# The order of calls on four compute engines after the gating stage of a fused linear-attention and expert-attention layer

### Which function is being tuned?

```python
xn = layernorm(x)
# linear attention, causal, per head
q, k = elu(xn @ Wq + bq) + 1, elu(xn @ Wk + bk) + 1;  v = xn @ Wv + bv
s_t = sum_{u<=t} k_u v_u^T;  z_t = sum_{u<=t} k_u
lin = (q_t s_t) / (q_t z_t + 1e-6) @ Wo + bo
# expert attention
logits = normalize(xn) @ normalize(sim_matrix) - sigmoid(gates)
rw = softmax over the experts with logits > 0 (the best two where none is)
Q, K, V = (sum_e rw[t, e] * (xn @ proj[e]) for proj in (q_proj, k_proj, v_proj))
attn = softmax(causal(Q K^T / 8)) @ V
ffn = sum_e rw[t, e] * (attn @ o_proj[e])
out = x + lin + ffn
```

### Which lines change?

No instruction is added, taken away or altered; the lists of the four engines are reordered past the gating stage, and one wait of `la_before` is set anew (2 * (NT - 1) in place of 2 * (NT - 1) - 1 + i // 2, for i = 0 and 2). On ACT the `elu_exp` and `elu_relu` calls go ahead of `w3_high(2)` and `w3_high(3)`. On DVE `elu(0)` goes ahead of `y_add(0, 0)`, `elu(1)` ahead of `y_add(0, 3)`, and `place_k` and `group_q` to earlier places. On PE `k_to_tokens` goes from behind `y(1, 0)` to behind `y(0, 3)`, `tile_states` two blocks forward, `weights_transpose` from behind `y(1, 7)` to behind `y(1, 5)`, and the first two `linear_scores` from behind `y(2, 1)` to around `y(1, 6)`. `soft_scores(2)` goes from ahead of `la_before(0)` to behind `probs_transpose(1)`. On ACT `soft_exp(2)` goes behind `q_high(3)` and `k_high_part(3)`.

```diff
--- before.py
+++ after.py
@@ -446,23 +446,23 @@
             w3_low(2)
             w3_low(3)
             y_add(0, 0)
+            v_low()
             y_add(0, 1)
-            v_low()
+            y_add(0, 2)
+            add_carry(1)
+            y_add(0, 3)
+            y_sum_s(0)
             residual()
-            y_add(0, 2)
-            y_add(0, 3)
-            add_carry(1)
             y_add(1, 0)
-            y_sum_s(0)
             y_add(1, 1)
             y_add(1, 2)
             y_sum_s(1)
-            eo_low()
-            add_carry(2)
             y_add(2, 0)
             y_add(2, 1)
             y_add(2, 2)
             y_sum_s(2)
+            add_carry(2)
+            eo_low()
             y_add(3, 0)
             y_add(3, 1)
             y_add(3, 2)
@@ -616,61 +616,61 @@
             w3_high(0)
             w3_high(1)
             gate_exp()
-            w3_high(2)
-            w3_high(3)
             elu_exp(0)
             elu_relu(0)
+            w3_high(2)
             elu_exp(1)
+            elu_relu(1)
+            w3_high(3)
             y_scale(0, 1)
             y_scale(0, 2)
-            elu_relu(1)
+            v_high()
             y_scale(0, 4)
             y_scale(0, 5)
-            v_high()
+            k_tokens_high()
             y_scale(0, 7)
-            k_tokens_high()
+            place_k(0)
             y_scale(1, 1)
-            place_k(0)
+            group_q(0)
+            place_k(1)
+            group_q(1)
             y_scale(1, 3)
-            group_q(0)
-            group_q(1)
+            keep_weights()
             y_scale(1, 5)
-            place_k(1)
             spread_v(2, 0)
+            y_scale(1, 7)
+            eo_high()
+            y_scale(2, 1)
+            y_scale(2, 3)
             spread_v(2, 1)
+            spread_v(2, 2)
+            q_high(0)
+            k_high_part(0)
+            y_scale(2, 5)
             cast_masks()
-            spread_v(2, 2)
-            y_scale(1, 7)
-            keep_weights()
             spread_v(2, 3)
-            y_scale(2, 1)
-            eo_high()
-            y_scale(2, 3)
-            y_scale(2, 5)
-            q_high(0)
+            k_high_part(1)
+            q_high(1)
             spread_v(3, 0)
+            spread_v(3, 1)
             y_scale(2, 7)
-            k_high_part(0)
-            q_high(1)
-            spread_v(3, 1)
             spread_v(3, 2)
             y_scale(3, 1)
+            spread_v(3, 3)
+            y_scale(3, 3)
             soft_exp(0)
-            spread_v(3, 3)
-            k_high_part(1)
-            y_scale(3, 3)
             k_high_part(2)
             probs_out(0)
-            soft_exp(1)
             q_high(2)
             y_scale(3, 5)
             y_scale(3, 7)
+            soft_exp(1)
+            probs_out(1)
             mixed_high(0, 0)
-            probs_out(1)
+            mixed_high(0, 1)
+            q_high(3)
+            k_high_part(3)
             soft_exp(2)
-            mixed_high(0, 1)
-            k_high_part(3)
-            q_high(3)
             mixed_high(1, 0)
             mixed_high(1, 1)
             probs_out(2)
@@ -1024,69 +1024,69 @@
             total_weight()
             invert_total()
             routing_weights()
+            elu(0)
             y_add(0, 0)
             values()
+            elu(1)
+            group_q(2)
             y_add(0, 3)
-            elu(0)
-            elu(1)
+            place_k(2)
+            place_k(3)
             y_add(0, 6)
-            group_q(2)
+            k_tokens_low()
             y_add(1, 0)
             y_sum_v(0)
-            k_tokens_low()
             y_add(1, 2)
+            mask_totals()
+            group_q(3)
             y_add(1, 4)
-            mask_totals()
-            place_k(2)
+            mask_scores(0)
+            y_finish(0)
             y_add(1, 6)
-            group_q(3)
-            place_k(3)
+            mask_scores(1)
             y_add(2, 0)
             y_sum_v(1)
-            mask_scores(0)
-            mask_scores(1)
-            y_add(2, 2)
             mask_prefix(0)
             mask_prefix(1)
-            y_finish(0)
+            y_add(2, 2)
+            y_finish(1)
             y_add(2, 4)
+            q_low(0)
+            k_low_part(0)
             mask_scores(2)
-            y_finish(1)
             y_add(2, 6)
-            q_low(0)
+            q_low(1)
+            k_low_part(1)
             y_sum_v(2)
             mask_prefix(2)
-            k_low_part(0)
+            y_add(3, 0)
             mask_scores(3)
-            y_add(3, 0)
-            q_low(1)
+            y_finish(2)
             row_max(0)
-            y_finish(2)
+            y_add(3, 2)
             mask_prefix(3)
-            k_low_part(1)
-            y_add(3, 2)
+            k_low_part(2)
+            y_add(3, 4)
             row_max(1)
-            y_add(3, 4)
-            k_low_part(2)
             q_low(2)
             y_add(3, 6)
             mix(0, 0)
             mix(0, 1)
+            la_guard(0)
             y_sum_v(3)
-            la_guard(0)
+            la_inverse(0)
             row_max(2)
-            la_inverse(0)
             y_finish(3)
             mix(1, 0)
             mix(1, 1)
             q_low(3)
+            la_guard(1)
             k_low_part(3)
-            la_guard(1)
+            la_inverse(1)
             la_values(0)
-            la_inverse(1)
+            invert_sums(0, 3)
+            la_values(1)
             row_max(3)
-            la_values(1)
-            invert_sums(0, 3)
             mix(2, 0)
             invert_sums(3, 4)
             mix(2, 1)
@@ -1243,7 +1243,7 @@
                 o = la_place(i)
                 if i % 2 == 0:
 
-                    pe.wait_ge(qk_low_ready, 2 * (NT - 1) - 1 + i // 2)
+                    pe.wait_ge(qk_low_ready, 2 * (NT - 1))
                 if i == 0:
                     pe.wait_ge(prefix_masked, NT)
                 if i == 1:
@@ -1374,72 +1374,72 @@
             gate_logits()
             project(0)
             project(1)
+            project(2)
             y(0, 0)
-            project(2)
             y(0, 1)
             y(0, 2)
             y(0, 3)
+            k_to_tokens()
             y(0, 4)
             y(0, 5)
             y(0, 6)
             y(0, 7)
             y(1, 0)
-            k_to_tokens()
             y(1, 1)
             y(1, 2)
+            tile_states()
             y(1, 3)
             y(1, 4)
-            tile_states()
             y(1, 5)
+            weights_transpose()
+            linear_scores(0)
             y(1, 6)
+            linear_scores(1)
             y(1, 7)
-            weights_transpose()
             y(2, 0)
             y(2, 1)
-            linear_scores(0)
-            linear_scores(1)
-            y(2, 2)
             chunk_states(0)
             chunk_states(1)
+            y(2, 2)
+            q_transpose(0)
             y(2, 3)
             y(2, 4)
-            linear_scores(2)
             k_transpose(0)
             y(2, 5)
+            linear_scores(2)
             y(2, 6)
-            q_transpose(0)
+            q_transpose(1)
+            k_transpose(1)
             y(2, 7)
             chunk_states(2)
+            y(3, 0)
             linear_scores(3)
-            q_transpose(1)
-            y(3, 0)
+            y(3, 1)
             soft_scores(0)
-            y(3, 1)
-            k_transpose(1)
-            chunk_states(3)
             y(3, 2)
             y(3, 3)
+            k_transpose(2)
+            chunk_states(3)
+            q_transpose(2)
             y(3, 4)
+            y(3, 5)
+            probs_transpose(0)
             soft_scores(1)
-            k_transpose(2)
-            q_transpose(2)
-            probs_transpose(0)
-            y(3, 5)
             y(3, 6)
             attend(0)
             y(3, 7)
-            soft_scores(2)
             la_before(0)
             la_within(0)
             la_before(1)
             la_within(1)
             probs_transpose(1)
+            soft_scores(2)
             la_before(2)
             la_within(2)
             attend(1)
-            la_before(3)
             q_transpose(3)
             k_transpose(3)
+            la_before(3)
             la_within(3)
             add_pairs(0, 0)
             probs_transpose(2)
```

### What does the profiler show before the change?

One profiled execution on the slowest core, in us unless ns is written; L12 is line 12 of the kernel. 1 busy time (PEld: TensorE's weight loads), 2 busy tenths in 40 slices (PEclk: granted clock), 3 DMA queues, 4 the chain that ended last, 5 costly groups with the idle time before them and its releaser, 6 DMA issues.

```text
span 62.3 us, 1564 instructions; the slowest of 8 cores (60.4 to 62.3 us)
## 1 busy us (share of the span) xinstructions
PE 53.8 (86%) x575; PEld 38.8 (62%) x575; DVE 48.0 (77%) x142; ACT 37.7 (61%) x93; POOL 42.2 (68%) x46
## 2 busy tenths in 40 slices
PE   4965799999399999749999999999959999999920
PEld 4943564275136565149578595666848789999910
DVE  2939976965859999997989999999397888438620
ACT  2510346589999999999332948888527566930000
POOL 6927983999769999998899573064994595391000
PEclk9999755559999999999999999999999999999998
DMA  0626999971020010001019799997000000000041
GB/s 0 179 66 159 294 241 298 327 319 45 13 45 12 15 21 0 0 0 26 0 46 130 110 280 207 220 208 146 21 0 0 0 11 0 0 0 0 0 126 42
DMA packets 4374, 5.62 MB, mean 90 GB/s; under 512 B 1408, under 2 KB 2560, under 8 KB 4368
## 3 DMA queue, kind: packets, MB, share of 16 engines
q1 hardware_dynamic: 4224, 5.43, 36.7%
q10 hardware_dynamic: 144, 0.10, 0.5%
HBM read 5.09 MB, written 0.29 MB: 86 GB/s over the span
## 4 chain that ended last, share of the span: by engine, by line
PE 31%; DMA 29%; ACT 20%; DVE 7%; issue 4%; SPq 3%; DVEq 0%
DMA rw_spread<-rw_rows 21%; ACT y_tmp L576 7%; PE out_ps L1349 7%; DMA x<-x_in 5%; PE g_ps L1335 4%; SPq L338 3%; PE g_ps L1359 3%; DMA rw_rows<-rw_t 3%; PE g_ps L1110 2%; ACT elu_e L514 2%; PE g_ps L1112 2%; PE g_ps L1328 2%; PE g_ps L1111 2%; ACT elu_r L518 2%; ACT acc_s L576 2%
## 5 line engine op out<-in xcount | busy, mean ns | idle before, releaser
L396 POOL TENSOR_TENSOR acc_s<-acc_s,y_tmp 128x384 f32<-128x384 f32 x13 | 13.4, 1027 | 6.5 <-ACT y_tmp L576 6.1
L1110 PE MATMUL y_ps<-w_hi,xt_hi 128*128 128x384 f16 x32 | 10.7, 335 | 1.4 <-ACT acc_s L576 1.0
L576 ACT ACTIVATE y_tmp<-y_ps,rw 128x192 f32<-128x192 f32 x26 | 9.6, 439 | 3.6 <-PE y_ps L1112 3.5
L1112 PE MATMUL y_ps<-w_hi,xt_lo 128*128 128x384 f16 x32 | 10.6, 332 | 0.0
L1111 PE MATMUL y_ps<-w_lo,xt_hi 128*128 128x384 f16 x32 | 10.6, 332 | 0.0
L421 POOL TENSOR_TENSOR mixed_lo<-mixed,mixed_hi 128x512 f16<-128x512 f32 x6 | 7.0, 1182 | 3.4 <-ACT mixed_hi L598 3.4
L894 DVE SCALAR_TENSOR_TENSOR acc_v<-y_ps,rw,acc_v 128x192 f32<-128x192 f32 x22 | 8.0, 407 | 0.8 <-PE y_ps L1112 0.8
L386 POOL TENSOR_TENSOR w_lo<-stage,w_hi 128x768 f16<-128x768 f32 x4 | 6.4, 1640 | 1.2 <-ACT w_hi L498 1.2
L940 DVE TENSOR_TENSOR mixed<-rw_spread,g_ps 128x512 f32<-128x512 f32 (+1 forms) x10 | 5.4, 574 | 2.0 <-DMA rw_spread<-rw_rows 1.0
L1110 PEld LDWEIGHTS y_ps<-w_hi,xt_hi 128*128 128x128 f16 x32 | 3.1, 97 | 5.2 <-ACT acc_s L576 1.7
L1122 PE MATMUL y_ps<-warm_bf 128*32 128x128 bf16 x48 | 4.9, 284 | 0.9 <-POOL warm_bf L353 0.9
(11 more groups left out here) (180 smaller groups left out, 148.0 us busy)
## 6 DMA issues: line engine op xcount, KB each, us to landing
rw_spread<-rw_rows SPq DMA_DIRECT2D x4, 512.0 KB, 10.6
stage<-w_in SPq DMA_DIRECT2D x4, 384.0 KB, 8.7
out_pack<-out_pack_in SPq DMA_DIRECT2D x1, 776.0 KB, 11.0
x<-x_in SPq DMA_DIRECT2D x2, 128.0 KB, 3.4
lin_pack<-lin_pack_in SPq DMA_DIRECT2D x1, 256.0 KB, 5.9
out<-out_sb SPq DMA_DIRECT2D x1, 192.0 KB, 2.0
v_blocks<-v_ones SPq DMA_DIRECT2D x8, 18.0 KB, 1.9
gate_pack<-gate_pack_in ACTq DMA_DIRECT2D x1, 99.0 KB, 3.1
```

What stands on the lines that cost most here:

```text
L396: g.tensor_tensor(acc_s[:, i, :, :], acc_s[:, i, :, :], y_tmp[:, count % TMP, :, :], ALU.add)\
L576: a_.activation(dst, bank[:, u * W3:(u + 1) * W3], ACT.Copy, scale=rw[:, i, 2 * p + u:2 * p + u + 1]).then_inc(y_read["S"], 1)
L1110: t_.matmul(dst, lh, rh, start=True, stop=False)
L1112: last = t_.matmul(dst, ll, rh, start=False, stop=True)
```

### How fast was the old version?

| | before |
|---|---|
| time, median of 3 runs | 64.29 us (64.2 to 65.1) |
| profiled execution: its time | 64.14 us |
| span of its slowest core (core 4); all cores | 62.3 us; 60.4 to 62.3 us |
| granted TensorE clock, mean: core 4; others | 0.940; 0.972 to 1.000 |
| PE busy | 53.8 us (86%) |
| DVE busy | 48.0 us (77%) |
| POOL busy | 42.2 us (68%) |
| ACT busy | 37.7 us (61%) |

### What did the forecast say?

Past the gating stage PE and DVE were taken to bound the kernel together, so only their idle time could be won: 0.7 + 0.66 = 1.36 us, with the tail evened out, giving 62.9 us, range 61.8 to 64.2 us.

### Faster or slower?

The kernel now needs 0.7% more time.

The changed kernel takes 64.94 us (median of 37 executions), the kernel before 64.62 us on the same chips; the ratio is 1.007, with a 95% interval of 1.0046 to 1.0094. It is slower by some 0.45 us, where 62.9 us was forecast. (Executions in which one die ran at a lower clock are left out of the ratios, not of the medians.)

What follows compares the result with a forecast made beforehand.

Steps and rivals of the forecast that it cites:

- 0.7 us won at the linear scores: PE's 1.01 us gap before the linear scores, from DVE's late place_k: some 0.7 us won, k_places being ready.
- 0.66 us at the wait for the broadcast routing weights: PE's 0.66 us gap before probs_transpose(1), at 45 us, was to go, with the transfers ending ahead of mix(0, 0).
- DVE's early gaps: DVE's idle times of 0.77 and 0.63 us early on: elu work put first removes both, about 1.4 us won.
- wait for group_q(3): A new wait of about 0.3 us expected around the linear scores, leaving some 0.7 of the 1.01 us won.
- PE's first gap, ahead of y(0, 4): PE's 1.05 us gap, from ACT's elu calls; k_to_tokens would now wait for k_t there, so nothing was counted.
- The stretch from y(2, 3) to la_before(0): PE's work between the linear scores and the late transposes: the forecast sum has no gain or loss for it.
- The broadcast of the routing weights: Weights reach rw_t about 3.5 us sooner than at 28.1 us; transfers, 13.21 us for the last, end near 41.5 us.
- The tail: End of PE's list, same work: soft_exp(2) may hold probs_transpose(2) for 0.1 to 0.3 us, about what smaller gaps give back.
- The way to a slower kernel that the forecast named: PE stalls at k_to_tokens, tile_states and weights_transpose for DVE: 2.5 us of waits against 1.4 won, 65.5 us; chance over 2% slower 0.07.

### Why was the forecast wrong?

The forecast was 62.9 us against 64.3 us, from 0.7 us won at the linear scores and 0.66 us at the wait for the broadcast routing weights. The kernel came out 0.7% slower.

**Main cause: PE waits anew for DVE at two places, worth some 0.9 and 0.6 us, more than the change won.** The larger one: the new order puts DVE's elu(1) and group_q(2) beside POOL's last w3_low call (the low halves of the last quarter of the expert weights) and the y_add behind it, and the two engines hold each other up. The two DVE calls together take 2.4 to 3.1 us over the eight cores with the change, against 1.5 to 1.9 us before. With that POOL call cut to a stub they take 1.1 to 1.3 us, and the changed kernel falls from 64.94 to 63.51 us, below the kernel before. The same cut in the kernel before is worth only about 0.5 us, so some 0.9 us of the 1.4 (roughly 0.3 to 1.6 by the intervals) belongs to the new order. The other is PE's wait for y_finish(2) at k_transpose(2), below: with it taken away the changed kernel took 64.23 us, level with the kernel before (ratio 0.998). The two were not taken away together.

The Trainium skill, "SBUF — State Buffer", section "Who interferes with whom", says that DVE and GpSimd share one pair of ports as an exclusive lock. By it a DVE instruction with two SBUF inputs contends with a GpSimd instruction that reads SBUF, a copy can too in some modes, and while one has the ports the other "fully blocks". The traces agree in the main: on core 0 elu(1) reads elu_e and elu_r, both in SBUF, and ends 0.54 us behind the POOL call that began before it; group_q(2), a copy from SBUF to SBUF, ends 0.27 us behind the next one. That is a little less than the 0.68 and 0.42 us that they take without a POOL call beside them. `values` and `y_add`, with an input in PSUM, keep their 0.68 and 0.74 us.

**0.7 us won by y(2, 3), from DVE's early gaps and the scores: the step that failed.** The gaps of 0.77 and 0.63 us did vanish, but the forecast added nothing to the lengths of DVE's calls. They filled the gaps, and the calls behind them came late. y_add(0, 3), behind elu(1) and group_q(2), freed PE's bank late (a wait of 0.93 us at y(0, 6) on five cores, of 0.28 us on the other three, which waited longer for k_t), and y_add(0, 6), behind both place_k calls (1.86 us), the next one (0.8 us at y(1, 1)). PE came to y(1, 1) at 21.26 us instead of 19.79, of which 0.47 us were there at y(0, 3) already. The wait for k_places before the scores did go, all 1.0 us of it, and no wait for group_q(3) took its place, though a wait of 0.5 us for y_add(1, 6) stands a little behind. That brought PE back to +0.37 us by y(2, 3), where 0.7 us had been forecast as won.

**PE's first gap, ahead of y(0, 4), was to stay and only change its cause, to k_to_tokens waiting for k_t.** It did, and counting nothing for it was near enough: a wait of 0.73 us for k_t (median; 0.53 to 1.87 over the cores, 1.82 on the slowest) in place of 1.28 us at y(0, 4) (median; 0.78 to 1.55, and 1.05 on the slowest).

**The stretch from y(2, 3) to la_before(0), counted as nothing.** This was the second miss. PE lost about 1.0 us there, so this term of the sum weighs as much as the first. k_transpose(2) came one block earlier on PE, while y_scale(2, 7) on ACT went behind the casts of k and q of tile 1 and more spread_v calls, so that POOL's sum and then y_finish(2) came later, and PE waited 0.77 us. With k_transpose(2) put one block later and y_scale(2, 7) two calls earlier the kernel took 64.23 us, 0.6 us less. The other 0.4 us of this stretch was not taken apart.

**The broadcast of the routing weights: the wait went, on less room than forecast.** PE's wait of 0.66 us is gone. On the slowest cores the weights came to rw_t at 25.9 us in place of 27.6, only 1.7 us sooner where 3.5 was forecast. The last broadcast took 14.0 us and landed at about 44.1 us, where 41.5 was forecast; that was enough because the first `mix` came late as well, at 45.1 us in place of 43.4. Moved alone in the kernel before, the transposition gave a ratio of 0.985 (0.973 to 0.997). That the median core won just 0.66 us between la_before(0) and add_pairs(0, 0) is chance: the four cores that had waited won 0.8 to 1.3 us there, the other four 0.3 us.

**The tail: counted as evened out, and lost 0.17 us.** That is within the 0.1 to 0.3 us named, but by luck. probs_transpose(2), which soft_exp(2) was to hold up, starts without a wait, and the time goes at soft_scores(3), whose first weight load waits 0.23 us for k_low_part(3) on DVE; nothing gave it back.

**The way to a slower kernel that the forecast named** was new waits of PE for DVE at k_to_tokens, tile_states and weights_transpose. The kind is right, the places are in part others: k_to_tokens did wait, the other two did not, and y(0, 6), y(1, 1), y(2, 1) and k_transpose(2) did. What it left out was that DVE's own calls would grow.

By the profiles the parts sum to +0.37 + 1.03 - 0.66 + 0.17 = 0.91 us for the median core. The timed difference, 0.45 us, is half of that. Part of the rest is the 0.47 us ahead of y(0, 3), of which only some 0.2 us came back in the profiles of other kernels with the same front. The forecast's gain of 1.36 us and this loss are of the same make, a few waits of 0.5 to 1 us moved between places.

### What carries over to other kernels?

When calls of VectorE are moved, look at what GpSimd runs at that time: a call with two SBUF inputs, or an SBUF-to-SBUF copy, must be costed together with the GpSimd call it will meet, while the calls that read PSUM kept their length here. In lists as tight as these, a gap closed in one engine's list is won only if the call that the next engine waits for also comes sooner, so follow each moved call to its consumer through every engine (here ACT, POOL, DVE, PE). A change made of many moves is best tested by its independent parts alone: one move alone gained 1.5% (0.3 to 2.7), and the whole lost 0.7%.

### What did the hardware show that was not expected?

- Behind a wait of PE the granted clock can fall. With the front in the order of before and the changed order behind it, PE waited 1.19 us at 31.5 us. On two of the eight cores the granted clock then fell: on core 1 it was 0.51 from 32.8 to 36 us, the lower of its two levels (1.2 of 2.4 GHz) nearly throughout, on core 0 0.73 from 32.4 to 38.6 us. These cores took 64.4 and 64.1 us, while core 3, with a wait of 1.21 us and a granted clock of 1.00 behind it, took 62.7 us, and core 7 waited 1.48 us and kept 1.00. So the length of the wait alone does not decide it, and why only two fell stays open. The stretches of core 1:

```profile
26.00:30.00 4.00, 3.00 (x24) 2.25 (x22) 3.58 (x8) 3.90 (x10) 3.68 (x5) 1.00 0.04 10
30.00:32.80 2.80, 1.61 (x18) 0.91 (x17) 2.52 (x7) 0.09 (x1) 2.63 (x2) 0.95 0.23 42
32.80:36.00 3.20, 3.20 (x11) 1.80 (x12) 1.44 (x4) 1.18 (x4) 1.21 (x2) 0.51 1.02 100
```

  (Columns: stretch, its length, busy time of PE, weight load, DVE, ACT and POOL, then granted clock, DMA share, GB/s.)
- Of two calls of DVE and POOL that meet, the one that began later grew. Where POOL's w3_low began ahead of elu(1) (three cores of the changed kernel) it kept its 1.64 us and elu(1) took 1.67 to 2.02 us; where elu(1) began first (the other five, by 0.01 to 0.55 us) it took 0.68 to 0.88 us and w3_low 1.83 to 2.17 us.
- The last broadcast of the routing weights took 13.0 to 13.5 us from issue to landing on four cores of the kernel before and 10.6 to 11.5 us on the other four. Only the first four waited for it, and they are the four slowest, 62.0 to 62.3 us against 60.4 to 61.2.
